# The side piece of an attention slot placed ahead of the value product

### What is the reference?

```python
q, k, v = (heads(x @ W.T + b) for W, b in ((Wq, bq), (Wk, bk), (Wv, bv)))
q, k = rope(q), rope(k)
scores = einsum('bhqd,bhkd->bhqk', q, k) / sqrt(16)
attn = softmax(where(causal, scores, -inf))
x = x + einsum('bhqk,bhkd->bhqd', attn, v) @ Wo.T + bo
logits = layernorm(x) @ router_w + router_b      # top 2 of 8, capacity 153
h, g = e_in @ w_c_fc + b_c_fc, e_in @ w_gate + b_gate
x = x + collect(silu(h * g) @ w_c_proj + b_c_proj, probs)
```

### What does the change do?

The three lines that issue a side piece move from the end of the slot to the place between the second pass of scores and the value product. Each piece and each quarter of the product keeps its slot, its operands and its waits. Slots that hold both are (g, u) = (0, 1), (0, 3), (0, 5), (0, 7), (1, 1), (1, 3), (1, 5), (2, 1), (2, 3), (2, 5), (3, 1), (3, 3) and (3, 5).

```diff
                         if second:
                             pass2(s - 2, (g - 2) % 4, u)
+                        if (g, u) in PIECES:
+                            piece(b, g, u)
                         if u in (3, 5, 7) and (not isinstance(b, int) or 0 <= s - 2 <= 31):
                             pv(s - 2, b - (g < 2), (g - 2) % 4, (u - 3) // 2)
                         if u == 1 and (not isinstance(b, int) or 0 <= s - 3 <= 31):
                             pv(s - 3, b - (g < 3), (g - 3) % 4, 3)
-                        if (g, u) in PIECES:
-                            piece(b, g, u)
```

### Where does the old version spend its time?

The page is one execution under the profiler, slowest core; times in us unless marked ns, Lnnn a source line. Parts: engine busy times, 40 slices in busy tenths (PEclk is TensorE's granted clock), DMA queues, the critical chain, the costliest instruction groups (busy, mean ns, idle before and its releaser), DMA issues. The chain is left out here.

```text
span 1232.9 us, 22795 instructions
## 1 busy us (share of the span) xinstructions
PE 1187.2 (96%) x8356; PEld 1006.9 (82%) x8356; DVE 737.4 (60%) x1560; ACT 483.2 (39%) x988; POOL 676.0 (55%) x948
## 2 busy tenths in 40 slices
PE   5799999999999999998999999999999999999998
PEld 4466767666666666587999999999999999999987
DVE  7877788888888877666433333333433333335876
ACT  2155454545455555543333323333333323233321
POOL 3335342626262631587666655566676665557773
PEclk9999999999999999999999999999999999999999
DMA  5876746555555554443121122131211221224635
GB/s 132 257 240 185 237 121 155 140 151 147 145 154 138 154 138 97 163 152 109 61 70 60 65 70 69 63 114 61 70 60 61 69 65 65 70 77 137 204 118 169
DMA packets 83678, 148.36 MB, mean 120 GB/s; under 512 B 9951, under 2 KB 61044, under 8 KB 79598
## 3 DMA queue, kind: packets, MB, share of 16 engines
q1 hardware_dynamic: 65664, 111.38, 31.3%
q0 software_dynamic: 7936, 26.34, 6.4%
q10 hardware_dynamic: 9968, 9.19, 2.3%
HBM read 93.57 MB, written 53.61 MB: 119 GB/s over the span
## 5 line engine op out<-in xcount | busy, mean ns | idle before, releaser
L1783 POOL TENSOR_TENSOR al<-hid,ah 128x384 fp32r<-128x384 f32 (+1 forms) x168 | 179.7, 1070 | 204.9 <-DVE ah L1630 204.9
L1594 ACT ACTIVATE fc<-ps,b_fc 128x384 f32<-128x384 f32 (+1 forms) x192 | 115.4, 601 | 441.3 <-PE ps L80 437.4
L1737 DVE SCALAR_TENSOR_TENSOR gated<-ps,b_gate,fc 128x384 f32<-128x384 f32 (+1 forms) x192 | 123.3, 642 | 208.6 <-PE ps L80 207.1
L902 DVE TENSOR_REDUCE mx<-ps 128x2 f32<-128x256 f32 (+3 forms) x256 | 206.6, 819 | 29.0 <-PE ps L486 27.5
L486 PE MATMUL ps<-kst,qst 65*128 65x256 f32 (+2 forms) x512 | 146.1, 367 | 4.7 <-DMA kst<-qk_parts 4.7
L662 ACT ACTIVATE probs<-ps 128x512 f32<-128x512 f32 (+1 forms) x256 | 122.9, 542 | 55.2 <-PE ps L504 53.4
L1724 DVE TENSOR_TENSOR o_sb<-ps,b_proj 128x256 f32<-128x256 f32 x80 | 33.9, 424 | 156.2 <-PE ps L80 145.7
L654 ACT ACTIVATE probs<-ps 128x256 f32<-128x256 f32 (+1 forms) x128 | 62.6, 490 | 127.6 <-PE ps L498 126.6
L1557 ACT ACTIVATE hid<-gated 128x384 f32<-128x384 f32 (+1 forms) x192 | 102.8, 535 | 16.2 <-POOL al L1783 8.8
L80 PE MATMUL ps<-xh,wg_hi 128*128 128x384 f32 (+1 forms) x384 | 103.5, 351 | 0.3 <-DVE gated L1737 0.3
L80 PE MATMUL ps<-xl,wg_hi 128*128 128x384 f32 (+1 forms) x384 | 103.0, 349 | 0.0
(11 more groups left out here) (213 smaller groups left out, 2498.0 us busy)
## 6 DMA issues: line engine op xcount, KB each, us to landing
qst<-qk_parts SPq DMA_DIRECT2D x62, 256.0 KB, 5.0
kst<-qk_parts SPq DMA_DIRECT2D x62, 256.0 KB, 5.4
qk_parts<-hilo SPq DMA_DIRECT2D x30, 512.0 KB, 4.2
slot_tokens<-zeros POOLq DMA_DIRECT2D x12, 816.0 KB, 6.2
rows<-slot_tokens SPq DMA_DIRECT2D x24, 384.0 KB, 3.9
slot_outputs<-o_sb SPq DMA_DIRECT2D x72, 128.0 KB, 1.7
raw<-in_wf SPq DMA_DIRECT2D x8, 1024.0 KB, 5.5
raw<-in_wg SPq DMA_DIRECT2D x8, 1024.0 KB, 7.2
```

Of the source, the lines that this page charges most:

```text
L902: V.reduce_max(mx[:, g % 2, 2 * pr:2 * pr + 2, i], both[:, :, 0:P * (i + 1)], AXX)\
L1594: A(fc[:, hc % 2, 0:width], ps[:, FC + hc % 2, 0:width], ACT.Identity, bias=b_fc[:, e, hc:hc + 1]).then_inc(fc_out, 1)
L1737: V.scalar_tensor_tensor(gated[:, hc % 2, 0:width], ps[:, GATE + hc % 2, 0:width], b_gate[:, e, hc:hc + 1], fc[:, hc % 2, 0:width], ALU.ad ...
L1783: G.tensor_tensor(al[:, at, 0:width], hid[:, hc % 2, 0:width], ah[:, at, 0:width].bitcast(F32), ALU.subtract).then_inc(al_done, 1)
```

### What were the times without the change?

| | |
|---|---|
| measured time, median of 3 | 1233.86 us |
| span of the profiled execution | 1232.9 us |
| PE busy over the span | 1187.2 us (96%) |
| VectorE, ScalarE, GpSimd busy over the span | 737.4, 483.2, 676.0 us |
| PE busy from 400 to 450 us | 49.40 us |
| VectorE, ScalarE busy from 400 to 450 us | 41.80, 25.05 us |
| granted PE clock in all 40 slices | 9 tenths or more |

### What was predicted before the run?

TensorE was taken to bound attention, its idle time setting the end. Costs of 8.4 + 2.8 + 3.0 less 2.7 us gained made 11.5 us, taken as 10 after absorption: 1244 us, range 1236 to 1251.

### Faster or slower?

The edit cost 0.55% of the run time.

The changed kernel takes 1239.76 us (median of 5 runs, 1239.52 to 1242.15), against 1233.86 us before: a ratio of 1.0055, 95% interval 1.0042 to 1.0068, or about 5 to 8 us more.

A forecast was written before the change was run, and what follows sets the result against it.

The forecast's parts named there:

- The max transpose behind `qk_b`: Attention, two slots of each of six iterations: qk_b ends later behind pv_sb, max transpose waits about 0.7 us; 8.4 us.
- The second xn transpose behind `xnT_lo`: Attention: TensorE reaches this transpose before xnT_lo ends, 0.5 us more in each of six iterations; 3 us.
- The second h transpose behind `hT`: Attention: ScalarE's order delays copy hT behind pv_sb, about 0.4 us more in each of seven waits; 2.8 us.
- The gain from earlier pieces: Attention: first logits and attention transposes come earlier; logits waits (1.7 us) and about 1 us behind attention tiles go.
- absorption by small waits: Small waits that exist already absorb some of the 11.5 us sum, so 10 us is taken.
- One reading beneath the forecast: TensorE between 100 and 820 us: all its waits are a few tenths of a us each.
- The rival: ScalarE's slack keeps its order from biting, earlier pieces remove most waits: near 1229 us; faster by over 0.3%: chance 0.06.

### Why was the prediction right, and which of its terms were off?

The forecast was 1244 us, 1236 to 1251, with slower at 84%; the kernel took 1239.76 us, 5.9 us more than before (ratio 1.0055).

**The main cause.** TensorE is the bound of attention, and the change exposed waits on it that the value product had covered. From 150 to 500 us, inside attention, TensorE was idle for 4.5 us before and for 12.3 us after. Over the whole attention pipeline, from the first to the last copy of the value product to `pv_sb`, it was idle for 9.3 us before and 17.4 us after, on the same matmuls. The larger part came by way of the order of ScalarE's program: with nothing but its copy to `pv_sb` moved behind its copies to `qk_b` and `hT`, the new order of TensorE idled for 6.2 us instead of 12.3 us, while the same edit under the old order took away only 1.0 us (4.5 to 3.6). Most of the rest is the second xn transpose (the transposed input), 3.3 us of waits for `xnT_lo`, the low part of the one before it. Four of the 13 slots, (0,1), (0,7), (1,1) and (2,1), do nearly all of it: with these four in the old order and nine in the new, the idle time from 150 to 500 us was 4.5 us and the ratio 1.0010; with the four alone in the new order it was 11.1 us.

**The max transpose behind `qk_b`, forecast 12 x 0.7 = 8.4 us.** `qk_b` is ScalarE's copy of a projection out of the bank that the max transpose needs; the forecast was that it comes behind the copy to `pv_sb`, and so late. The mechanism and the count were right: 12 waits. The size was off: they took 4.6 us, 0.38 us each. With the two projection slots (1,1) and (2,1) alone in the new order the kernel took 3.4 us more. The step that failed took the delay of `qk_b` to be a whole ScalarE copy, 0.65 us or more, and all of it to be a wait. But `pv_sb` started at 415.78 and `qk_b` at 416.27, 0.49 us apart, although the copy is listed with 0.60 us: two neighbouring ScalarE instructions overlap by 0.11 us. The Trainium skill, page "ScalarE: Activation LUTs", section "What ACT_TABLE_LOAD costs", gives about 93 ns for this overlap; the trace agrees. And not all of the delay was a wait. Ahead of the transpose TensorE has a matmul of the second pass of scores. In the kernel before it is this one:

```profile
409.51 0.52 PE L504 MATMUL ps<-qst,kst 66*128 66x384 f32 x2
```

It ended at 410.03, 0.11 us after `qk_b` (409.92). Counted from the end of the block that stands last in the slot, `qk_b` ended 0.72 us later before (projection, 409.20) and 1.24 us later after (value product, 415.71; `qk_b` 416.95), and this matmul 0.83 and 0.92 us later. So `qk_b` slipped by 0.52 us, of which 0.09 us were taken up by the matmul and about 0.06 us by the slack that was there, and 0.38 us were left as the wait.

**The second xn transpose behind `xnT_lo`, forecast 3 us.** The forecast was that TensorE comes to this transpose 0.5 us before VectorE has written `xnT_lo`, six times. Right: the wait grew from 0.3 to 3.3 us over attention, and with this piece alone, slot (0,7), in the new order the attention pipeline grew by 2.7 us.

**The second h transpose behind `hT`, forecast 2.8 us.** The forecast added 0.4 us to each of seven waits, for the delay of the copy `hT` behind the copy to `pv_sb`. This step missed its size by much: the waits grew from 1.9 to 2.5 us over the whole of attention, six of them from 0.20 to 0.29 us each. That delay was there already. In the kernel before (start, us, instruction):

```profile
393.88 0.57 ACT L678 ACTIVATE pv_sb<-ps 128x512 f32<-128x512 f32 x1
394.36 0.57 ACT L701 ACTIVATE hT<-ps 128x512 f32<-128x512 f32 x1
```

In the changed kernel:

```profile
399.87 0.60 ACT L678 ACTIVATE pv_sb<-ps 128x512 f32<-128x512 f32 x1 [0.16 <-PE ps L515]
400.37 0.59 ACT L701 ACTIVATE hT<-ps 128x512 f32<-128x512 f32 x1
```

The two copies stood one right behind the other in both. With `hT` ahead of `pv_sb` in ScalarE's program its waits fell to 0.5 us under the new order of TensorE and from 1.9 to 0.3 us under the old one, so the order of ScalarE's program is what makes them, before the change as after it.

**The gain from earlier pieces, forecast 2.7 us.** The forecast was that the waits for the logits (1.7 us) and about 1 us behind the attention tiles go, as their producers now come earlier. This step failed. With only the other nine slots in the new order, those that were to bring it, the kernel was not faster (1.0001 to 1.0020), and the wait for the logits stayed at 1.7 to 1.9 us. Only one wait of 0.5 us, of the router's product for the attention result, is gone. The timeline of the changed kernel shows why. The columns are start, us, instruction:

```profile
406.25 0.28 PE L521 MATMUL ps<-consts_sb,lgT 128*128 128x128 f32 x1
...
407.08 1.51 DVE L790 TENSOR_SCALAR xn<-x_in,mv,rs 128x256 f32<-128x256 f32 x4
...
408.51 0.18 DVE L819 TENSOR_TENSOR logits<-ps,rb_all 128x32 f32<-128x32 f32 x1
```

The logits transpose was done at 406.5, but in VectorE's own program a maximum and then the normalisation of `xn`, which takes 1.51 us, stand ahead of the logits, until 408.5. The wait came from VectorE's order, not from a late transpose.

**The sum.** The terms as measured in waits of TensorE: 4.6 + 3.0 + 0.6 - 0.5 = 7.7 us, where the forecast had 8.4 + 3.0 + 2.8 - 2.7 = 11.5 us and then took 10 us. The attention pipeline grew by 10.0 us (446.0 to 456.0): 8.1 us of idle time, and 1.9 us by which the same matmuls took longer. The granted clock was 0.59 from 88 to 92 us, which makes about 1.6 us of these. With the four slots alone in the new order the clock stayed at 1.00 in the pipeline, and it grew by 8.1 us.

The profiled span grew by 4.8 us only: 1.8 us were given back ahead of the first of these copies (76.3 against 74.5 us), 2.8 us between the last of them and the last `fc` of the experts (684.2 against 681.4 us), and 0.6 us in the tail. In that execution the granted clock was higher at some of these places (from 30 to 60 us 0.94 before and 1.00 after; from 540 to 560 us 0.93 and 1.00), and of the 2.8 us, 1.8 us are less busy time on the same matmuls and 1.0 us is less idle time. That fits the clock as the main source, but no run here ties it to the change. The forecast spoke of absorption by small waits; in this execution the time came back outside attention instead. That the total still fell into the range owes something to luck: two costs were forecast 6.0 us too high together, a gain of 2.7 us was forecast of which 0.5 us came, and some 5 us came back that no step had forecast.

One reading beneath the forecast was wrong without harm: not all waits of TensorE between 100 and 820 us are a few tenths of a us. One for gathered rows took 3.2 us and one for `onehot_bf` 2.4 us, both behind attention; inside it, from 150 to 500 us, none is longer than 0.5 us.

The rival, that ScalarE has slack (busy about half the time) so that its order does not bite, was wrong: changing that order alone took 6.0 us of TensorE's idle time away. What counts on such an engine is what stands ahead in its program, not how busy it is.

### What carries over to other kernels?

Work that fills the bounding engine between "my input was asked for" and "my input is needed" is cover; before moving it, look for each consumer on the other engines at what its own program has ahead of that consumer. If two products of one engine change places, let the engine that takes them out change its order as well (here it took TensorE's idle time in attention from 12.3 back to 6.2 us, though the whole time fell by 1 us only). An earlier producer brings nothing where the consumer stands behind other work in its own program: read the rows of the consumer first. And for effects of half a per cent compare the idle and the busy time of the stage, not the whole time alone.

### What was not expected of the hardware?

The same program spreads with the granted clock of TensorE by as much as the change cost. The kernel with the four slots (0,1), (0,7), (1,1) and (2,1) alone in the new order took 1240.51 us at a mean clock of 0.998, 1243.35 us at 0.995, and 1245.58 to 1246.33 us at 0.993 to 0.995 in three more runs. The clock is not all of it: at 0.993 to 0.995 the kernel before took 1233.2 to 1237.0 us, and the fully changed one at 0.994 and 0.995 1242.15 and 1240.70 us. So the four slots alone cost some us more than the full change, which has more slots in the new order, and why is open; the one trace of that kernel, of its fastest run, doesn't show it.

The kernel with ScalarE's order repaired idled 6 us less in attention than the changed kernel and took 1238.69 us, only 1 us less: its six runs had a mean clock of 0.988 to 0.992, the changed kernel's five 0.994 to 0.998. Behind attention its matmuls took 676.4 us, against 670.5 us for the same ones in the changed kernel. In its profile the clock fell to 0.50, the level of 1.2 GHz, from 584 to 588 us and from 1184 to 1188 us, both times after 4 us in which TensorE was busy for 2.07 and 1.19 us. With 2.13 and 2.92 us busy in 4 us each, from 580 to 588 us, the changed kernel kept 1.00; after 1.78 us busy from 1180 to 1184 us it, too, fell, to 0.57. The Trainium skill, page "TensorE: Matmul & The Clock Gate", section "Part 1: The HAM clock gate (the "warmup" mystery)", says that the array runs at half its clock until activity releases it; these falls behind idle time and the two levels agree with it. Whether the shorter attention shifts these joints so that the clock falls more often, or whether it does so by chance, was not settled.
